# First dense half beside five stages instead of four, with the index columns copied by ScalarE

### What does this kernel compute?

```python
h = relu(layernorm(x))
deg = segment_sum(ones, dst); inv_deg = 1 / maximum(deg, 1)
def sage(h, Wn, Ws, bs):
    return h @ Ws.T + bs + (segment_sum(h[src], dst) * inv_deg) @ Wn.T
x = x + sage(relu(sage(relu(sage(h, ...1)), ...2)), ...3)      # layer 1
h = relu(layernorm(x))
ho = mean_by_dst(h[src] - edge_attr)                            # layer 2
hi = mean_by_src(h[dst] - edge_attr)
x = x + batchnorm((ho @ W_O.T + b_O + hi @ W_I.T + b_I + h @ W_S.T + b_S) / 3)
...                                                             # layers 3 and 4
```

### What was edited?

The dense groups are divided among five stages (45, 43, 44, 44 and 20), the fifth being G3. For that, stage A also computes the third layer's dense result of each edge's source (five matmuls and one addition a step) and stores it, x_src gets eight buffers, and G3 gathers from the new table TB3 with the same index as G1 and G2. G3's parts are set at later steps. In all five, ScalarE copies the index columns that GpSimd's gathers and scatters read; before, GpSimd did it in the first four. Sweeps of different lengths may share a stage. A, G1 to G3, in short:

```diff
-CHUNKS = 4
+SHARES = (45, 43, 44, 44, 20)
...
         @block.scalar
         def _(act):
-            sweeps(act, dense.scalar, None)
+            sweeps(act, dense.scalar, scalar)
...
     # positions, on GpSimd
-                f.landed(s_pg, i - 4, u, 64)
                 v = u % 4
-                nc.gpsimd.tensor_copy(c_dst[v][:], i_position[:, bass.ds(i * TILE, TILE)]).then_inc(s_pi, 1)
-                nc.gpsimd.tensor_copy(c_pos[v][:], posf[:, bass.ds(i * TILE, TILE)]).then_inc(s_pi, 1)
                 f.wait(s_pi, i * 2 + 2)
...
+        def position_columns(act):
+            def body(i, u, has):
+                v = u % 4
+                Flow(act, has, m).landed(s_pg, i - 4, u, 64)
+                nc.scalar.activation(c_dst[v][:], i_position[:, bass.ds(i * TILE, TILE)], ACT.Copy).then_inc(s_pi, 1)
+                nc.scalar.activation(c_pos[v][:], posf[:, bass.ds(i * TILE, TILE)], ACT.Copy).then_inc(s_pi, 1)
...
     # lookup
-                copy_index(nc, i_row, c_dst, s_i2, i, u)
                 gather(pool, f, c_dst, s_i2, i, u, NODES, got, s_lk)
...
+        def row_columns(act):
+            def body(i, u, has):
+                Flow(act, has, m).landed(s_lk, i - 4, u, 64)
+                scalar_index(nc, i_row, c_dst, s_i2, i, u)
...
     # A, on TensorE and on VectorE
+                        f.after(s_x1, i - 6)
+                        nc.tensor.matmul(r3[0:EP, :], m.ones16[:, 0:EP], m.b3parts[:], start=True, stop=False, skip_group_check=True)
+                        for c in range(TILE):
+                            last = nc.tensor.matmul(r3[0:EP, c * D:(c + 1) * D], a2T[(u - 5) % 4][:, c * EP:(c + 1) * EP], m.w["self3"],
+                                                    start=False, stop=True, skip_group_check=True)
+                        last.then_inc(s_m3, 1)
...
+                        f.after(s_m3, i - 5)
+                        f.landed(s_3o, i - 9, v)
+                        nc.vector.tensor_tensor(x1[v][:], r3[0:EP, :].rearrange("p (c f) -> p c f", c=TILE), xs[(w - 5) % 8][:], ALU.add)\
+                          .then_inc(s_x1, 1)
...
     # G1 and G2 (take)
-                next_index(nc, f, m.i_tb, idx, s_i, i + 1, u + 1, s_g)
-                if has(i):
-                    f.landed(s_vo, i - 4, u)
-                    f.after(s_hl, i - 4)
-                    gather(pool, f, idx, s_i, i, u, table, V_whole, s_g)
+                f.landed(s_vo, i - 4, u)
+                f.after(s_hl, i - 4)
+                gather(pool, f, idx, s_i, i, u, table, V_whole, s_g)
...
+        def scalar(act):
+            def body(i, u, has):
+                Flow(act, has, m).landed(s_g, i - 4, u, 64)
+                scalar_index(nc, m.i_tb, idx, s_i, i, u)
...
     # G3 (incoming), now in beside(..., 4, ..., unroll=8)
+                    f.after(s_h, i - 8)
+                    gather(pool, f, idx, s_i, i, w, m.TB3, x_whole[u - w:u - w + 4], s_g)
...
+                if has(i - 4):                     # VectorE; the subtraction was at i - 2
+                    v = (u - 4) % 4
                     f.after(s_h, i - 4)
...
+                if has(i - 1):                     # ScalarE; the root was at i, ReLU at i - 1, index at i + 4
+                    w = (u - 1) % 4
+                    ln.root(f, i - 1, w)
                     if has(i + 3):
+                        scalar_index(nc, m.i_tb, idx, s_i, i + 3, w)
+                if has(i - 3):
+                    v = (u - 3) % 4
+                    f.after(ln.s_nb, i - 3)
+                    f.after(s_v, i - 7)
+                    ln.relu(h[v], [x[(u - 3) % 8][:, c, :] for c in range(TILE)], v).then_inc(s_h, 1)
...
+                if has(i - 5):                     # TensorE; it was at i
+                    f.after(s_v, i - 5)
+                    first_last_sums(nc, m, V[(u - 5) % 4], i - 5).then_inc(s_hl, 1)
```

More of the change, by code:

```diff
@@ L50, in together, with step @@
 def together(eng, parts, unroll=4, back=3, ahead=3):
[L52 to L68, removed]
+    begin = min(p[0] for p in parts)
+    while parts:
+        start = unroll * -(-max(begin, back + 1) // unroll)
+        rounds = max(0, min((n - special - ahead - start) // unroll for _, n, _, special, _ in parts))
+        short = min(last for _, _, last, _, _ in parts)
+        end = start + unroll * rounds
+        stop = max(end, short + 1)
+        def step(i):
+            for first, n, last, _, body in parts:
+                if first <= i <= last:
+                    body(i, i % unroll, lambda g: 0 <= g < n)
+        for i in range(begin, start):
+            step(i)
+        if end > start:
+            with eng.Fori(start // unroll, end // unroll) as k:
+                for u in range(unroll):
+                    for _, _, _, _, body in parts:
+                        body(k * unroll + u, u, lambda g: True)
+        for i in range(end, stop):
+            step(i)
+        begin, parts = stop, [p for p in parts if p[2] >= stop]
 def slot_value(g, s, slots=4):
@@ L533, in __init__, with beside, in_fours @@
         self.sync, self.vector, self.scalar, self.tensor, self.stored = sync, vector, scalar, tensor, stored
-def beside(nc, m, a, P, chunk, sync=None, vector=None, gpsimd=None, tensor=None, sync_once=None, sync_end=None, vector_end=None,
-           gpsimd_end=None):
+def beside(nc, m, a, P, chunk, sync=None, vector=None, scalar=None, gpsimd=None, tensor=None, sync_once=None, sync_end=None, vector_end=None,
+           gpsimd_end=None, unroll=4):
     groups = -(-m.N // ROWS)
-    first = chunk * groups // CHUNKS
-    dense = DenseFirst(nc, m, a, P, first, (chunk + 1) * groups // CHUNKS - first)
+    borders = [sum(SHARES[:k]) * groups // sum(SHARES) for k in range(len(SHARES) + 1)]
+    first = borders[chunk]
+    dense = DenseFirst(nc, m, a, P, first, borders[chunk + 1] - first)
+    def in_fours(part):
+        first, n, last, special, body = part
+        return first, n, last, special, lambda i, u, has: body(i, u % 4, has)
     def sweeps(eng, own, other, first_other=False):
-        together(eng, ([other(eng)] if other and first_other else []) + ([own(eng)] if own else []) + ([other(eng)] if other and not first_other else []),
-                 back=7, ahead=4)
+        together(eng, ([other(eng)] if other and first_other else []) + ([in_fours(own(eng))] if own else [])
+                 + ([other(eng)] if other and not first_other else []), unroll=unroll, back=7, ahead=4)
     with nc.Block() as block:
@@ L737, in edges_setup @@
     m.i_dst = m.sb("i_dst", [128, T], I32)
-    m.i_src2 = m.sb("i_src2", [128, T], I32)
     m.i_dstf = m.sb("i_dstf", [128, T], I32)
@@ L752, in edges_setup @@
     m.KT = nc.dram_tensor("keys_type", [T, EP], F32, kind="Internal").ap()
-    gathers, scatters = (m.i_src, m.i_dst, m.i_src2, m.i_tb), (m.i_dstf, m.i_srcf)
+    gathers, scatters = (m.i_src, m.i_dst, m.i_tb), (m.i_dstf, m.i_srcf)
     NODES = nc.dram_tensor("degree_and_position", [LOW * NH, 2], F32, kind="Internal").ap()
@@ L851, in _ @@
                 nc.vector.memset(index[96:128], int(BIG)).then_inc(s_pad, 1)
-            dve.wait_ge(s_pad, 8)
+            dve.wait_ge(s_pad, 7)
             dve.wait_ge(s_ld, 16 * 9)
@@ L1023, in store_positions @@
             return 0, n, n - 1, 0, body
+        def position_columns(act):
[4 more added lines that the diff above has]
+                nc.scalar.activation(c_pos[v][:], posf[:, bass.ds(i * TILE, TILE)], ACT.Copy).then_inc(s_pi, 1)
+            return 0, n, n - 1, 0, body
         def fill(sp):
@@ L1028, in fill @@
             sp.dma_start(m.kext[EP + 1:EP + 2, :], m.kext[EP - 1:EP, :]).then_inc(s_ext, 16)
-        beside(nc, m, a, P, 0, gpsimd=store_positions, gpsimd_end=lambda pool: finish(pool, s_pg, n, 64), sync_once=fill,
+        beside(nc, m, a, P, 0, scalar=position_columns, gpsimd=store_positions, gpsimd_end=lambda pool: finish(pool, s_pg, n, 64), sync_once=fill,
                sync_end=lambda sp: sp.wait_ge(s_ext, 16 * 3))
@@ L1065, in table_rows @@
             nc.vector.tensor_tensor(m.i_tb[0:EP], total[:], epos[:], ALU.add).then_inc(s_f, 1)
[L1067 to L1073, removed]
+        beside(nc, m, a, P, 1, vector=copy, vector_end=table_rows, scalar=row_columns, gpsimd=look_up)
     keep.close()
@@ L1234, in edges_start @@
         hd = P.slots("h_dst", [EP, TILE, D])
-        xs_whole, xs, xd_whole, xd = gathered(P, "x_src", "x_dst")
+        xs_whole, xs = gathered(P, "x_src", count=8)
+        xd_whole, xd = gathered(P, "x_dst")
+        x1_whole, x1 = edge_slots(P, "x1")
         hs_whole, hs = edge_slots(P, "h_src")
@@ L1245, in edges_start @@
         s_is, s_id, s_gs, s_gd = P.sem("idx_s"), P.sem("idx_d"), P.sems("got_src"), P.sems("got_dst")
-        s_xo, s_vo, s_ho, s_1o, s_2o = (P.sems(k) for k in ("xd_out", "v_out", "hd_out", "a1_out", "a2_out"))
+        s_xo, s_vo, s_ho, s_1o, s_2o, s_3o = (P.sems(k) for k in ("xd_out", "v_out", "hd_out", "a1_out", "a2_out", "x1_out"))
```

(133 more changed lines are left out.)

### What does the profiler show before the change?

The page is one execution under the profiler, slowest core; times in us unless marked ns, Lnnn a source line. Parts: engine busy times, 40 slices in busy tenths (PEclk is TensorE's granted clock), DMA queues, the critical chain, the costliest instruction groups (busy, mean ns, idle before and its releaser), DMA issues. The chain is left out here.

```text
span 6058.5 us, 110883 instructions
## 1 busy us (share of the span) xinstructions
PE 4575.0 (76%) x24851; PEld 3414.3 (56%) x24851; DVE 3998.5 (66%) x15232; ACT 2957.9 (49%) x6844; POOL 3705.2 (61%) x3959
## 2 busy tenths in 40 slices
PE   3895856669999998536757656999999979965564
PEld 1573634446786687535645435876666645544564
DVE  4884755556775787644357557769999979964321
ACT  0594745543683685432211102558888865544100
POOL 0466667750660570275757813758888878647687
PEclk7997977779999999757989887579999989975787
DMA  3363546659888887755767696544444445524565
GB/s 102 131 209 110 181 154 208 208 178 305 270 274 278 274 286 274 230 157 175 244 154 155 106 231 183 159 144 170 171 171 171 171 143 165 159 92 145 141 119 80
DMA packets 716273, 1101.88 MB, mean 182 GB/s; under 512 B 103251, under 2 KB 386117, under 8 KB 715740
## 3 DMA queue, kind: packets, MB, share of 16 engines
q1 hardware_dynamic: 542490, 859.92, 43.2%
q0 software_dynamic: 137600, 175.02, 13.8%
q10 hardware_dynamic: 36000, 64.94, 2.9%
HBM read 665.19 MB, written 456.37 MB: 185 GB/s over the span
## 5 line engine op out<-in xcount | busy, mean ns | idle before, releaser
L1098 POOL DMA_INDIRECT G_x<-node_table,G_idx x400 | 398.8, 997 | 567.5 <-ACT G_idx L1084 446.2
L1098 POOL DMA_INDIRECT G_V<-layer_rows,G_idx x400 | 385.1, 963 | 124.0 <-issue 113.8
L1127 PE MATMUL bank<-first_last_indicators,G_V 125*128 (+1 forms) x1600 | 271.8, 292 | 181.5 <-DVE G_V L1775 181.4
L1954 POOL DMA_INDIRECT node_table<-H_out,H_idx x200 | 323.0, 1615 | 122.9 <-issue 55.0
L1127 PEld LDWEIGHTS bank<-first_last_indicators,G_V 125*128 125x128 f32 x1600 | 276.1, 260 | 185.6 <-issue 131.1
L1954 POOL DMA_INDIRECT out<-O_out,O_idx x200 | 316.4, 1582 | 91.3 <-issue 58.1
L2195 PE MATMUL bank<-O_r,O_eq 125*125 125x128 f32 x1592 | 230.8, 315 | 145.9 <-ACT O_out L2207 109.7
L1475 PE MATMUL bank<-B_S,B_V 127*128 127x125 f32 x2000 | 287.0, 289 | 54.0 <-DVE B_S L1451 37.3
L2768 ACT ACTIVATE P_h<-P_x,P_nb,P_rs 128x128 f32<-128x128 f32 x784 | 320.3, 479 | 0.0
L2195 PEld LDWEIGHTS bank<-O_r,O_eq 125*125 125x125 f32 x1592 | 223.3, 228 | 153.4 <-issue 153.4
L1475 PEld LDWEIGHTS bank<-B_S,B_V 127*128 127x128 f32 x2000 | 258.0, 201 | 72.9 <-issue 58.5
(11 more groups left out here) (487 smaller groups left out, 14946.5 us busy)
## 6 DMA issues: line engine op xcount, KB each, us to landing
P_x<-node_table SPq DMA_DIRECT2D x196, 512.0 KB
B_V<-values SPq DMA_DIRECT2D x250, 256.0 KB, 4.1
BN_g<-node_table SPq DMA_DIRECT2D x195, 256.0 KB
out<-P_out SPq DMA_DIRECT2D x195, 256.0 KB
node_table<-G_xg SPq DMA_DIRECT2D x97, 512.0 KB
values<-G_V SPq DMA_DIRECT2D x150, 256.0 KB
layer_rows<-A_a SPq DMA_DIRECT2D x100, 256.0 KB, 3.2
layer_rows<-B_rows SPq DMA_DIRECT2D x100, 256.0 KB
```

Source lines behind the costliest of these rows:

```text
L1098: pool.indirect_dma_start(out=rows[u][:, c, :], out_offset=None, in_=table, in_offset=bass.IndirectOffsetOnAxis(ap=idx[u][:, c:c + 1], axi ...
L1127: last = nc.tensor.matmul(m.bank[7][:, bass.ds((i * TILE + c) * 2, 2)], V[0:EP, c, :], m.ind[0:EP, bass.ds(i * TILE + c, 1), :].rearrange( ...
L1954: pool.indirect_dma_start(out=table, out_offset=bass.IndirectOffsetOnAxis(ap=idx[u][:, c:c + 1], axis=0), in_=out[u][:, c, :], in_offset=N ...
```

### How fast was the old version?

| | us |
|---|---|
| profiled execution | 6060.17 (span 6058.5) |
| positions: first load of x to last scatter | 207.8 to 509.9; a step of GpSimd 6.0 |
| lookup: first index copy to last copy by VectorE | 521.0 to 805.4 |
| A: first gather to last first/last sum | 816.8 to 1337.2 |
| G1: first load of x to last ScalarE instruction | 1536.2 to 1815.2 |
| G3: first gather to last store issued | 2517.3 to 2778.7 |
| two index copies of positions and the wait behind them | 0.20, 0.18 and 0.85 to 0.87 |
| 960 to 970 ns gather or scatter and its issue gap | 0.95 to 0.98 and 0.30 |

### What was predicted before the run?

Stages were taken as bound differently: G1 by TensorE (busy 220 of 220 us), G3 before the change by GpSimd. Terms -28 + 25 + 100 + 50 + 3 gave +150 us: 6205 us, range 6110 to 6270.

### What happened to the run time?

New time over old: 1.0334, so slower.

The kernel takes 6265.49 us against 6061.08 us (medians of eight runs each), a ratio of 1.0334 with a 95% interval of 1.0321 to 1.0348: 204 us slower.

What follows compares the result with a forecast made beforehand.

Steps and rivals of the forecast that it cites:

- The two gathering stages: G1 and G2: steps slow from 5.43 to about 6.9 us, costing 65 less 13, so plus 50 us in each.
- the ring: In G1 and G2, GpSimd can't run ahead: 8.3 to 8.5 us plus a 5.4 us TensorE step, 13.9 for two steps.
- the forecast's links: After TensorE's dense part in G1 and G2: index ready about 1.3 us later, gathers about 5.1, landing some 1.8.
- The give-back of 13 us for five groups fewer: In G1 and G2, having five dense groups fewer was to save 13 us of the 65 us cost.
- The lookup: Lookup stage: the same ring through VectorE, about 6.3 us a step against 5.6, plus 25 us.
- The positions stage: Positions stage: nothing waits for scatters, copies leave GpSimd, 6.0 to 5.15 us a step, minus 28 us.
- The fifth stage with dense groups (G3): G3 with 20 groups: ScalarE and VectorE need about 7 us a step for 24 steps, plus 50 us.
- Stage A: Stage A: five matmuls and one addition hide behind eight gathers a step, plus 3 us.
- The forecast's rival: Whole kernel: gathers stay ahead, no ring forms, G3 costs only 40 us, time 6035 us; chance of faster 0.09.

### Why was the prediction right, and where its terms were off?

The forecast was 6205 us (6110 to 6270) and slower; the kernel measured 6265.49 us against 6061.08, ratio 1.0334 (1.0321 to 1.0348). The direction and the cause held, the size was short by 60 us. That the time still lies within the range is partly luck: the stages that the change touches lost 220 us in the traces, 70 more than forecast, and the untouched rest of the kernel, for which nothing was forecast, took 26 us less.

**The main cause.** Two stages, G1 and G2, gather table rows for the edges of one step (four tiles of 125, tile i for short) in each step of the dense work, and the lookup stage does the same with the nodes' positions. There ScalarE now writes the index of tile i at the end of its dense step i, while TensorE (in the lookup VectorE) must have the gathered rows of tile i at its step i+1. GpSimd used to write its own indices and to run up to four steps ahead; now it can't. Index copy, gathers, landing, sums and the next dense part form a ring of two steps. It lengthened G1 with the layer behind it by 100 us, G2 with its layer by 87 and the lookup by 33. With the index written two tiles ahead in these three stages, and nothing else altered, the kernel took 5982.37 us instead of 6265.49. With ScalarE's copies alone put into G1 and G2 of the kernel before, it took 6275.34 us. Both ways the mechanism is shown, not argued.

**The two gathering stages, forecast plus 50 us each.** Measured plus 100 and plus 87. The forecast put the ring at 13.9 us for two steps, 6.9 a step against 5.43, over 44 steps, less 13 us for five dense groups fewer. The ring itself was sized rightly. The kernel after with two idle products in TensorE's wait ran at 6.92 us a step for 125 us of G1, at a granted clock of 1.00. Inside the ring the forecast's links were off and made up for each other: from the end of the dense part to the finished index it is 0.4 to 0.8 us, not 1.3, and from there to GpSimd's first gather 0.80 us, where a few tenths were assumed. In the turn that starts at 1702.49 us, dense part to sums is 7.7 us, against the 8.3 to 8.5 of the forecast. Two terms failed:

- The mean step is 7.68 us in G1 and 7.30 in G2, which is 34 and 18 us more over 44 steps than with 6.9. In some turns the rows land late: 1.5 to 4.7 us after the last gather, more than 3 us for 10 of the first 37 tiles of G1, where the forecast had 1.8 for all. And after a wait of 2.23 us TensorE's clock had fallen: the eight sums took 1.87 us instead of 0.95, and the window's granted clock is 0.90. Both can be told apart in the rows, as an estimate. Over the 28 turns from 1600 to 1820 us, sums and next dense part take 6.47 us in the mean, against 5.74 in the stretch of 6.92 us a step (0.37 a step, about 16 us in G1); the way from dense part to sums takes 8.86 against 8.08 (0.39 a step, about 17 us). For G2 the same estimate gives about 10 us each. Two and four idle products placed into the wait brought the clock to 0.97 and 0.99 and the two stages with their layers down by 11 and 12 us, the medians to 6244.54 and 6254.64 us. So the clock is worth 10 to 30 us of a loss of 204. Why some rows land late stays open.
- The give-back of 13 us for five groups fewer did not come. The five groups save 27 us of dense steps, but the tiles beside them are then handled behind the last group. From the last product of the last dense group to the last sums it is 41.2 us in G1 and 38.5 in G2, where it was 4.0: GpSimd is no longer ahead and starts the gathers of six tiles in that time, where it started none. That turns minus 13 into about plus 10 and plus 7. With the index two tiles ahead this end of G1 takes 24.8 us, and G1 with its layer is 10 us shorter than before.

GpSimd's first gather also comes late, 12.7 us after the first load of x in G1 instead of 0.8, as ScalarE has to pass the first dense steps. That costs little: TensorE's first sums come 19.0 us after that load, and came 16.1 us after it before.

The "Trainium skill" page "TensorE: Matmul & The Clock Gate", section "HAM oscillation — how this bites in real kernels", describes the fall of the clock: a wait for data throttles TensorE again and again. The trace agrees on the fall (0.90), while the runs with a filled wait show that here it is the smaller part of the loss.

**The lookup, forecast plus 25.** Measured plus 33, with a step of 6.66 us against 5.60: the same ring through VectorE.

**The positions stage, forecast minus 28.** Measured minus 23. GpSimd's step fell from 6.02 to 5.15 us as forecast (200 scatters from 219.5 to 475.5). The stage doesn't turn into a ring because no dense work waits for its scatters: ScalarE needs only those of four steps earlier.

**The fifth stage with dense groups (G3), forecast plus 50.** Measured plus 22. A step of G3 with a dense group takes 6.45 us (square roots at 2765.89 and 2785.25, three steps), not 7, with ScalarE 107 of 110 us busy; and the stage is no part of the loss. With the dense groups back in four stages and none in G3, and the indices two ahead, the kernel took 5999.24 us against 5982.37 with 20 groups in G3. With the ring in place it holds too: G1 and G2 with their layers grew by 218 us with 49 groups each (the kernel before with ScalarE's copies alone) and by 186 with 44, and G3 costs 22.

**Stage A, forecast plus 3.** A and the layer behind it together grew by 1.5 us.

**The rest of the kernel** was taken as unchanged and was 25.7 us shorter in the trace after: 3254.1 us against 3279.8. The traces of the other kernels in which this rest has the same code show 3254.4 (two products), 3265.4 (four), 3269.1 (indices two ahead) and 3276.1 us (G3 without dense groups), and the kernel before with the copies alone 3280.3. Why it varies is open.

**The other side.** The forecast's rival was gathers that stay ahead and a time of 6035 us. The change becomes that with the indices two ahead, and the gain was under-estimated: 5982.37 us. The lookup gave 35 us instead of 15, and G3 cost 22 instead of 40.

### What carries over to other kernels?

Handing a small copy to another engine also hands that engine's place in the program to the gathers behind it: ask at which step of the new engine the copy stands, and at which step the data is needed. Where the two are one step apart and gather plus landing is longer than a step, as here (4.7 and 1.8 us against 5.4), write the index further ahead. Two tiles were enough here; three or four were not measured. The sign in this profile was a stage in which every engine has idle time and three of them wait for one another in a circle. A second thing to ask is what is left when a shared stage loses work: here the time of the groups that left came back as tiles that ran without a group beside them.

### What did the runs show that was not expected?

- From ScalarE's finished index copy to GpSimd's first gather it is 0.80 us (1702.69 to 1703.49 after the change, and 0.81 from 1745.57 to 1746.38 with two products in TensorE's wait), against 0.16 us of idle time when GpSimd had made its copy a step ahead itself.
- The rows of four gathers can be used 1.5 us after the last one's end or 4.7 us after it, in the same stage.
- In G3 the granted clock is 1.00 beside the dense groups, with TensorE busy for 94.95 of 110 us, and 0.50 behind them, with 39.73 of 110 us. Without dense groups, in the kernel before, it was 0.50 too, with 72.66 of 200 us.
- More work on TensorE made the kernel no slower: four products in its wait in each of 100 steps, 1.73 us a time and so some 170 us in all, and the time went from 6265.49 to 6254.64 us, within the spread.
